# Softmax denominators by a transposing sum and one small matmul per four head pairs

### What is the reference?

```python
q = hidden_states @ Wq
k = encoder_hidden_states @ Wk
v = encoder_hidden_states @ Wv
...
logits = jnp.einsum('bhqd,bhkd->bhqk', q, k) * scale
...
logits = logits + col_bias[None, None, :, :]
probs = jax.nn.softmax(logits, axis=-1)
out = jnp.einsum('bhqk,bhkd->bhqd', probs, v)
out = out.transpose(0, 2, 1, 3).reshape(B, HW, HEADS * HEAD_DIM)
out = out @ Wo + bo
out = out + residual
```

### Which lines change?

The sum over tokens is taken by VectorE's reduction in its transposing form, for each head, straight from the exponentials. It leaves partial sums in 16 columns per head, in 128 columns for four pairs. One matmul with these as the weights and `comb` as the moving operand (32 columns, ones where the row and the column agree modulo 32) adds up the four groups of 32 partitions. The reciprocal is taken of 128x32 values instead of 128x512. Four DMAs write them to a DRAM buffer, from which one DMA per step spreads the rows of a pair over 128 partitions; it is issued after the row of maxima. The multiply of `o_f` moves from VectorE to GpSimd. ScalarE's `halves` and GpSimd's `folds` are gone, and `bc` has four buffers.

```diff
-                if 0 <= k - NORM + 1 < LAST - 4:
-                    spread(k - NORM + 1)
-                if k == LAST:
-                    for j in range(LAST - 4, LAST):
-                        spread(j)
                 if ok(k + 1):
                     max_row(k + 1)
+                if 0 <= k - NORM + 1 < LAST - 4:
+                    spread(k - NORM + 1)
+                if k == LAST + 1:
+                    for j in range(LAST - 4, LAST):
+                        spread(j)
...
+            def rows_of(n):
+
+                sp.wait_ge(rec_done, n + 1)
+                for i in range(4):
+                    need(sp, bc_in[i], 16 * (n - 1))
+                for r in range(4):
+                    sp.dma_start(rows_d[n % 2, :, r, :], rec[:, :]).then_inc(row_in, 16)
+
             def spread(k):
                 i, n = k % 4, k // 4
...
+                sp.wait_ge(row_in, 64 * (n + 1))
+                need(sp, on_done, k - 3)
+                sp.dma_start(bc[:, i, :], rows_d[n % 2, 2 * i:2 * i + 2, :, :].rearrange("h r q -> (h r) q")
+                             .unsqueeze(1).to_broadcast([8, 16, Q]))\
+                  .then_inc(bc_in[i], 16)
...
+                if k > 0 and k <= LAST and k % 4 == 0:
+                    rows_of(k // 4 - 1)
...
             def denominators(n):
 
-                pe.wait_ge(fold_done, 8 * n + 8)
+                pe.wait_ge(ds_done, 8 * n + 8)
                 need(pe, rec_done, n)
-                for j in range(4):
-                    mm = pe.matmul(sum_ps[32 * j:32 * j + 32, :], ssel[:, :], fold[:, j, :], start=True, stop=True)
-                mm.then_inc(sum_done, 1)
+                pe.matmul(sum_ps[:, 0:32], dsum[:, n % 2, :], comb[:, :], start=True, stop=True).then_inc(sum_done, 1)
...
-            def halves(k):
-                if k % 4 == 0:
-
-                    need(act, sum_done, k // 4)
-                if k == 2:
-
-                    act.wait_ge(v_out, 16 * B * LAYERS)
-                for h in range(2):
-                    act.wait_ge(p_done, 2 * k + h + 1)
-                    nc.scalar.copy(fold[h * D:(h + 1) * D, k % 4, :], probs[(1 - h) * D:(2 - h) * D, k % 2, h, :])\
-                      .then_inc(half_done, 1)
...
+            def sums(k):
+                need(dve, sum_done, k // 4 - 1)
+                for h in range(2):
+                    dve.wait_ge(p_done, 2 * k + h + 1)
+                    nc.vector.tensor_reduce(dsum[:, k // 4 % 2, 32 * (k % 4) + 16 * h:32 * (k % 4) + 16 * h + 16],
+                                            probs[:, k % 2, h, :].rearrange("p (b q) -> p b q", q=32), AX_X, ALU.add,
+                                            apply_transpose=True).then_inc(ds_done, 1)
 
             def reciprocals(n):
                 dve.wait_ge(sum_done, n + 1)
 
-                for b in range(2):
-                    need(dve, bc_in[b], 16 * 2 * n)
-                nc.vector.reciprocal(rec[:, :], sum_ps[:, :]).then_inc(rec_done, 1)
+                need(dve, row_in, 64 * n)
+                nc.vector.reciprocal(rec[:, :], sum_ps[:, 0:32]).then_inc(rec_done, 1)
...
-                if ok(k - NORM):
-                    normalise(k - NORM)
+                if ok(k):
+                    sums(k)
...
+            def normalise(k):
+                pool.wait_ge(bc_in[k % 4], 16 * (k // 4 + 1))
+                pool.wait_ge(oun_done, k + 1)
+                nc.gpsimd.tensor_tensor(o_f[:, k % OBUF, :], o_f[:, k % OBUF, :], bc[:, k % 4, :], ALU.mult).then_inc(on_done, 1)
...
             for k in STEPS:
-                if ok(k):
-                    folds(k)
                 if ok(k - NORM):
+                    normalise(k - NORM)
                     o_low(k - NORM)
```

More of the change, by code:

```diff
@@ L53, in two_cross_attentions @@
     sup_d = nc.dram_tensor("sup_d", (4, HW), F32, kind="Internal").ap()
+    rows_d = nc.dram_tensor("rows_d", (2, 8, 4, Q), F32, kind="Internal").ap()
     x1_d = nc.dram_tensor("x1_d", (C, ROWS), F32, kind="Internal").ap()
@@ L78, in two_cross_attentions @@
         probs = sb("probs", [P, 2, 2, Q], F32)
-        fold = sb("fold", [P, 4, Q], F32)
+        bc = sb("bc", [P, 4, Q], F32)
         o_f = sb("o_f", [P, OBUF, Q], F32)
@@ L85, in two_cross_attentions @@
         w_st = sb("w_st", [P, WBUF, 4, P], F32)
-        rec = sb("rec", [P, Q], F32)
-        bc = sb("bc", [P, 2, Q], F32)
+        tok = sb("tok", [P, T], F32)
+        v_st = sb("v_st", [P, 2, Q], F32)
+        dsum = sb("dsum", [P, 2, P], F32)
+        rec = sb("rec", [P, 32], F32)
         mred = sb("mred", [P, 2, 32], F32)
@@ L91, in two_cross_attentions @@
         warm = sb("warm", [P, 1], F32)
-        ssel = sb("ssel", [P, 32], F32)
+        comb = sb("comb", [P, 32], F32)
         bo_s = sb("bo_s", [P, LAYERS, XT], F32)
@@ L103, in two_cross_attentions @@
         k_lo = [probs[:, m // 2, m % 2, :] for m in range(4)]
-        v_s = [bc[:, :, :], fold[:, 2:4, :]]
-        tok = rec
-        ind = fold[:, 0:2, :].rearrange("p a n -> p (a n)")
+        v_s = [v_st[:, :, :], bc[:, 2:4, :]]
+        ind = bc[:, 0:2, :].rearrange("p a n -> p (a n)")
         ind_a, ind_b, ind_n = (ind[:, i * T:(i + 1) * T] for i in range(3))
@@ L110, in two_cross_attentions @@
         row_s = ind[:, 3 * T + 64:3 * T + 128]
-        ints = fold[:, 2, :].bitcast(I32)
+        ints = bc[:, 2, :].bitcast(I32)
         ext = o_f[:, 4, 0:LAYERS * T].rearrange("p (l t) -> p l t", l=LAYERS)
@@ L159, in two_cross_attentions @@
         pv_done = sem("pv_done")
-        half_done = sem("half_done")
-        fold_done = sem("fold_done")
+        ds_done = sem("ds_done")
         sum_done = sem("sum_done")
@@ L164, in two_cross_attentions @@
         rec_done = sem("rec_done")
-        bc_in = [sem(f"bc_in{i}") for i in range(2)]
-        bcl_in = [sem(f"bcl_in{i}") for i in range(2)]
+        row_in = sem("row_in")
+        bc_in = [sem(f"bc_in{i}") for i in range(4)]
         on_done = sem("on_done")
@@ L188, in two_cross_attentions @@
                 TILES.append((None, (n - 9) // 4))
-        BIAS_STEPS = 3 + 4 + 3 + 4
+        BIAS_STEPS = 3 + 3 + 4 + 3 + 4
         DVE_CONSTS = BIAS_STEPS + LAYERS * (2 * NI + 2 + 2)
-        POOL_CONSTS = 10
+        POOL_CONSTS = 7
         L1 = NCH * PAIRS
@@ L373, in max_row @@
                              mrow[:, buf, :].bitcast(F32)).then_inc(mrow_in[buf], 16)
+            def rows_of(n):
[4 more added lines that the diff above has]
+                    sp.dma_start(rows_d[n % 2, :, r, :], rec[:, :]).then_inc(row_in, 16)
             def spread(k):
                 i, n = k % 4, k // 4
-                sp.wait_ge(rec_done, n + 1)
-                if k < 2:
+                if k < 4:
                     sp.wait_ge(v_out, 16 * B * LAYERS)
[L381 to L387, removed]
+                sp.wait_ge(row_in, 64 * (n + 1))
[3 more added lines that the diff above has]
+                  .then_inc(bc_in[i], 16)
             dup_q(0)
@@ L394, in _ @@
                     dup_q(k + 2)
+                if ok(k + 1):
+                    max_row(k + 1)
                 if 0 <= k - NORM + 1 < LAST - 4:
                     spread(k - NORM + 1)
-                if k == LAST:
+                if k == LAST + 1:
                     for j in range(LAST - 4, LAST):
                         spread(j)
-                if ok(k + 1):
-                    max_row(k + 1)
                 c, s = k // PAIRS, k % PAIRS
@@ L679, in exps @@
                 need(act, pv_done, k - 1)
-                need(act, fold_done, 2 * k - 2)
+                need(act, ds_done, 2 * k - 2)
                 for h in range(2):
@@ L728, in _ @@
                     copy_o(k - 1)
-                if ok(k):
-                    halves(k)
                 if ok(k - NORM):
@@ L765, in tables @@
                 link(nc.vector.tensor_scalar(ident[:, :], tok[:, 0:P], row_s[:, 0:1], None, ALU.is_equal))
+                link(nc.vector.tensor_tensor(comb[:, :], ident[:, 0:32], ident[:, 32:64], ALU.add))
+                for n in (64, 96):
+                    link(nc.vector.tensor_tensor(comb[:, :], comb[:, :], ident[:, n:n + 32], ALU.add))
                 for n, lo in enumerate((EXT, EXT + 2)):
@@ L927, in _ @@
             nc.gpsimd.memset(warm[:, :], 0.0).then_inc(pool_c, 1)
-            nc.gpsimd.memset(ssel[:, :], 1.0).then_inc(pool_c, 1)
+            pool.wait_ge(pool_c, 3)
+            nc.gpsimd.memset(kb[EXT:P, :, :].bitcast(F32), 0.0).then_inc(pool_c, 1)
             pool.wait_ge(pool_c, 4)
-            nc.gpsimd.memset(ssel[D:P, 0:16], 0.0).then_inc(pool_c, 1)
+            nc.gpsimd.memset(kb[EXT:EXT + 1, :, :].bitcast(F32), 1.0).then_inc(pool_c, 1)
             pool.wait_ge(pool_c, 5)
-            nc.gpsimd.memset(ssel[0:D, 16:32], 0.0).then_inc(pool_c, 1)
+            nc.gpsimd.memset(qa[EXT:P, :, :, :].bitcast(F32), 0.0).then_inc(pool_c, 1)
             pool.wait_ge(pool_c, 6)
[L935 to L940, removed]
```

(4 more changed lines are left out.)

### What did one profiled run look like?

One profiled execution on the slowest core, in us unless ns is written; L12 is line 12 of the kernel. 1 busy time (PEld: TensorE's weight loads), 2 busy tenths in 40 slices (PEclk: granted clock), 3 DMA queues, 4 the chain that ended last, 5 costly groups with the idle time before them and its releaser, 6 DMA issues.

```text
span 1164.9 us, 16953 instructions
## 1 busy us (share of the span) xinstructions
PE 1126.1 (97%) x5056; PEld 784.0 (67%) x5056; DVE 793.4 (68%) x1098; ACT 680.6 (58%) x1166; POOL 560.7 (48%) x400
## 2 busy tenths in 40 slices
PE   6988989999999999999999999999999999999988
PEld 6886645766666666676666666667666666666657
DVE  7654587677676666767776776777676767667764
ACT  4443686656565566656665665656665656656551
POOL 2000355645545464555555466555454554655552
PEclk9998999999999999999999999999999999999999
DMA  7995455363555546364655655353546455453633
GB/s 254 310 273 170 139 126 133 78 153 77 150 140 132 136 98 155 68 168 98 187 142 145 169 129 145 82 156 84 148 121 176 104 121 127 98 146 79 159 74 100
DMA packets 94761, 161.66 MB, mean 139 GB/s; under 512 B 18512, under 2 KB 34000, under 8 KB 94672
## 3 DMA queue, kind: packets, MB, share of 16 engines
q1 hardware_dynamic: 93696, 158.42, 53.1%
q10 hardware_dynamic: 912, 2.12, 0.5%
q0 software_dynamic: 64, 0.03, 0.0%
HBM read 69.75 MB, written 23.13 MB: 80 GB/s over the span
## 4 chain that ended last, share of the span: by engine, by line
PE 89%; DMA 4%; DVE 2%; issue 2%; SPq 1%; ACT 1%; POOL 1%; DVEq 0%; ACTq 0%; POOLq 0%
PE bank L524 31%; PE bank L455 29%; PE bank L506 10%; PE bank L473 5%; PE bank L486 5%; PE bank L515 3%; PE bank L572 3%; PE bank L562 3%; DMA o_f<-Wk 2%; PE bank L496 1%; DMA qa<-qa 1%; SPq L287 1%; DMA v_d<-fold 1%; DVE o_lo L824 0%; DMA res<-Wk 0%
## 5 line engine op out<-in xcount | busy, mean ns | idle before, releaser
L956 POOL TENSOR_TENSOR fold<-fold,probs 64x512 f32<-64x512 f32 x256 | 380.9, 1488 | 535.5 <-ACT fold L694 517.1
L625 ACT CAST qa<-bank 64x512 fp32r<-64x512 f32 x256 | 148.7, 581 | 209.6 <-PE bank L455 206.5
L804 DVE TRANSPOSE_TENSOR_REDUCE mred<-bank 128x16 f32<-128x512 f32 x256 | 167.7, 693 | 145.5 <-PE bank L473 144.9
L524 PE MATMUL bank<-o_hi,wo_hi 128*128 128x512 f32 x512 | 224.0, 438 | 2.3 <-DVE res L891 1.8
L524 PE MATMUL bank<-o_lo,wo_hi 128*128 128x512 f32 x512 | 201.4, 393 | 0.0
L524 PE MATMUL bank<-o_hi,wo_lo 128*128 128x512 f32 x512 | 200.4, 391 | 0.0
L963 POOL TENSOR_TENSOR o_lo<-o_f,o_hi 128x512 fp32r<-128x512 f32 x128 | 170.6, 1333 | 27.9 <-ACT o_hi L708 10.6
L524 PEld LDWEIGHTS bank<-o_hi,wo_hi 128*128 128x128 f32 x512 | 96.1, 188 | 128.1 <-issue 74.6
L796 DVE TENSOR_TENSOR qb<-bank,qa 64x512 fp32r<-64x512 f32 x256 | 171.4, 669 | 14.2 <-ACT qa L625 9.9
L708 ACT CAST o_hi<-o_f 128x512 fp32r<-128x512 f32 x128 | 79.5, 621 | 155.8 <-DVE o_f L876 155.4
L694 ACT COPY fold<-probs 64x512 f32<-64x512 f32 x256 | 158.5, 619 | 10.5 <-PE bank L515 5.0
(11 more groups left out here) (86 smaller groups left out, 1200.2 us busy)
## 6 DMA issues: line engine op xcount, KB each, us to landing
bc<-rec SPq DMA_DIRECT2D x126, 256.0 KB, 3.6
qa<-qa SPq DMA_DIRECT2D x128, 128.0 KB, 2.2
qb<-qa SPq DMA_DIRECT2D x128, 128.0 KB, 2.3
x_f<-x_d SPq DMA_DIRECT2D x36, 256.0 KB, 3.2
x_f<-xT SPq DMA_DIRECT2D x32, 256.0 KB, 3.3
res<-xT SPq DMA_DIRECT2D x32, 256.0 KB, 3.6
x_d<-res SPq DMA_DIRECT2D x32, 256.0 KB, 3.4
res<-x_d SPq DMA_DIRECT2D x28, 256.0 KB, 3.4
```

What stands on the lines that cost most here:

```text
L524: mm = pe.matmul(out_bank(u)[:, :], wt[:, hf, t, kk, :], oo[:, 4 * hf + kk, :], start=(kk == 0 and n == 0), stop=(kk == 3 and n == 2))
L625: nc.scalar.copy(qa[0:D, buf, h, :], q_bank(k)[h * D:(h + 1) * D, :]).then_inc(qhi_done, 1)
L804: nc.vector.tensor_reduce(mred[:, buf, 16 * h:16 * h + 16], lg_ps[buf][h][:, :].rearrange("p (b q) -> p b q", q=32), AX_X, ALU.max, apply_ ...
L956: nc.gpsimd.tensor_tensor(fold[at, k % 4, :], fold[at, k % 4, :], probs[at, k % 2, h, :], ALU.add).then_inc(fold_done, 1)
```

### How fast was the old version?

| | |
|---|---|
| median of three runs | 1162.33 us (1159.89 to 1162.47) |
| the profiled execution: time / span | 1166.67 us / 1164.9 us |
| TensorE matmul busy | 1126.1 us, 97% |
| VectorE busy | 793.4 us, 68% |
| ScalarE busy | 680.6 us, 58% |
| GpSimd busy | 560.7 us, 48% |
| granted TensorE clock, mean | 0.993 |

### Did it help?

Run time went down by 1.2%.

The changed kernel took 1149.4 us (median of five runs, 1142.81 to 1151.43) against 1162.33 us (five runs, 1159.89 to 1164.88). The ratio is 0.9883, 95% interval 0.9852 to 0.9913: faster by 1.2%. The profiled execution was the fastest of the five, 1142.81 us with a span of 1141.0 us and a granted clock of 0.994. In a second session the same kernel took 1149.98 us (1146.7 to 1150.35), and its profile, span 1148.6 us at a clock of 0.987, is nearer to the median.

A forecast was written before the change was run, and what follows sets the result against it. The prediction took TensorE, busy for 97% of the span, to bound the kernel. From 1162.3 us it took 24 us for the denominators and added 2 us for the end: 1140 us, range 1131 to 1152.

The forecast's parts named there:

- What TensorE saves: In TensorE's queue, one 32-column matmul of 0.25 us replaces eight summing matmuls of 0.99 us, 32 times: 24 us gained.
- The other engines: VectorE, ScalarE and GpSimd get lighter; GpSimd takes about 3.5 us per step against 7.7; no gain entered the sum.
- The end: After the last sums, rows, spread and four GpSimd rounds take about 21 us against 16.5; some 2.5 us waiting.
- The rows are harmless, as they have a step of slack, and the spread's new place can only help: Rows' DRAM trip has over a step of slack; the spread behind the maximum row can only help that transfer; no cost.
- strongest way to the other side: Small row packets and blocking waits in SyncE's queue cost 1 us every four steps, more at the end: 1172 us; slower 0.06.

### Why was the prediction right, and why 9 us low?

The forecast was 1140 us, 1131 to 1152, and faster; the kernel took 1149.4 us, faster by 12.9 us (ratio 0.9883, interval 0.9852 to 0.9913), inside the range. The gain comes from TensorE's own queue, where a small matmul of 0.22 us took the place of eight that cost 0.99 us, in every fourth step. That it came to 12.9 us and not to 22 is due to the time that SyncE takes to issue DMAs. The number would have been further off if two gains that the sum did not hold, some 4 us in the first steps and 3 us in others, had not made up for part of the loss; in this the forecast was lucky.

- **What TensorE saves: right.** The forecast said that the denominators cost TensorE 0.99 us in every fourth step, and that one small matmul would cost 0.25 us, a gain of 0.74 us, 24 us in all. In the undisturbed part a step with denominators fell from 8.72 to 7.95 us, 0.77 us, and 32 of them are 24.6 us. The small matmul costs 0.22 us.
- **The other engines: right, and worth more than said.** VectorE, ScalarE and GpSimd had been called lighter, and nothing was counted for it. In the first eleven steps, where TensorE has little other work, VectorE at least had been on the path: TensorE waited 4.7 us for its maxima, and 0.8 us in the changed kernel. Those steps fell from 71.5 to 65.8 us. Of these 5.7 us the sum had held 1.5, for two denominator steps. Some later steps, in which TensorE had waited for VectorE, brought 3.1 us more.
- **The end: right.** Some 2.5 us of waiting at the end had been forecast, from rounds of 3.5 us on GpSimd. From the last probs-by-v matmul to the end it took 36.4 us instead of 33.6, with a wait of 2.3 us for GpSimd's subtraction; a round was 3.3 us.
- **The rows are harmless, as they have a step of slack, and the spread's new place can only help: the step that failed.** The slack of the rows was there, and what the spread's new place is worth no run shows. But the sum had no term for SyncE's issuing time. The four row DMAs take 2.54 us of its queue every fourth step, and in six of those steps the queue also issues nine loads of keys, 5.3 us. Together with the usual ones this is more than a step of 7.73 us. In the three worst, steps 32, 64 and 96, the next copy of q is issued some 6 us late, where it was some 4 us late in the kernel before; TensorE waits about 3 us, and in some executions then runs at a lower granted clock for some microseconds. The other three, steps 28, 60 and 92, lose about 1 us each. The time above the undisturbed step lengths around the key loads rose from 8.0 us to 15.3 us in one traced execution, whose time was 1142.8 us, and to 21.2 us in another, whose span was 7.6 us longer and near the median.

The main cause of the shortfall is thus SyncE's queue, overfilled where row issues and key loads fall into one step. In the trace near the median the steps around the key loads took 13.2 us more of excess than in the kernel before, and steps 120 to 122, where row issues meet five loads of residuals, 2.5 us; less the unforeseen gains of some 7 us, that is the 9 us. With the key loads moved by one and two steps the changed kernel took 1137.4 us, and the kernel before with the same move 1158.9 us: 21.5 us of gain instead of 12.9. With only the issuing engine of the row DMAs changed, from SyncE to ScalarE, and every transfer kept, the kernel took 1142.2 us against 1150.0 us beside it, and the excess around the key loads was back at 7.4 us. The copy of q was then issued 11.8 us after the one before it instead of 13.8, and it still landed after 4.4 us. So what the change added is issuing time. Slow transfers are in these steps too (the copy of q lands after 3.3 to 4.7 us instead of 2.3), with and without the rows, and they turn the lateness into a wait.

The forecast's strongest way to the other side had named the place, SyncE's queue, but laid it to "the blocking waits" and small packets, and put it into every fourth step at 1 us, which gave 1172 us. SyncE waited only 0.8 us in all for the reciprocals ahead of the rows; it was the issuing that filled the queue. An ordinary step has room for the 2.54 us: its copies of q are issued in time. What the trace of before could have told is that its three longest steady steps (10.73, 9.27 and 8.99 us instead of 7.73) are steps with key loads, and that the copy of q was issued 3.7 us late in one of them: there was no room left before the change came.

Not tried: the keys apart and the rows from ScalarE together, and the residual loads spread out that fill step 120. Why the copy of q lands late among the key loads stays open.

### What carries over to other kernels?

A queue that issues DMAs is an engine with its own budget: add up its issue times (here 0.4 to 0.7 us each) in the fullest step, not in the mean one, before adding issues. Steps that are already longer than their neighbours mark where a small addition turns into a wait of the bounding engine. A wait can cost TensorE more than its length, as the clock behind it was lower in some executions and not in others (0.79, 0.73 and 1.00 behind waits of about 3 us): compare medians, and look at which execution a trace came from.

### What did the runs show of the hardware that was not expected?

- The clock behind a wait. In TensorE-bound steps the granted clock stood at 0.79 for 8 us behind a wait of 2.95 us, at 0.73 behind one of 3.45 us, and at 0.52 for 4 us and 0.85 for the next 10 us behind one of 2.6 us in another step. These are mixtures of 1.2 and 2.4 GHz. But it stayed at 1.00 behind a wait of 3.17 us, and with the rows issued by ScalarE it stood at 0.57 for 4 us behind one of only 1.84 us. So the length of a single wait did not decide it here. The Trainium skill, in "TensorE: Matmul & The Clock Gate", section "What's actually happening", says that the clock is set by how busy TensorE has been recently; the falls stand behind waits, which agrees. The mean clocks of the four other executions of the first session, 0.987 to 0.991 against 0.994, go with 5 to 9 us more time.
- The form of a broadcast. Spreading a row from DRAM to 128 partitions with four stored copies of each row let the copy of q land after 2.3 us; with one copy, read by 64 partitions instead of 16, it landed after 5.9 us, the loads of x after 9.3 us instead of 4.3, and the kernel took 1266.7 us instead of 1149. The edit changed both how many stored rows are read and how the transfer is laid out, 2 times 64 rows instead of 8 times 16, and the runs don't show which of them makes it slow.
